# Attention scores on eight 32x64 tiles over four PSUM banks, with the mask written by ScalarE in two halves

**Trace summary.** One profiled execution on the slowest core, in us unless ns is written; L12 is line 12 of the kernel. 1 busy time (PEld: TensorE's weight loads), 2 busy tenths in 40 slices (PEclk: granted clock), 3 DMA queues, 4 the chain that ended last, 5 costly groups with the idle time before them and its releaser, 6 DMA issues.

```text
span 950.1 us, 33865 instructions
## 1 busy us (share of the span) xinstructions
PE 919.2 (97%) x13620; PEld 788.6 (83%) x13620; DVE 547.8 (58%) x1326; ACT 518.5 (55%) x1238; POOL 214.0 (23%) x333
## 2 busy tenths in 40 slices
PE   9788999999999999999999999999999999999896
PEld 5566888888878878878778887999999999999554
DVE  3765766766776766866766763333443344434456
ACT  1455665756756656666666653444444444444473
POOL 2021322222222232132231322111111111111242
PEclk9999999999999999999999999999999999999999
DMA  9630321321222222122221032121221100000005
GB/s 307 189 81 18 87 61 40 99 45 49 85 44 81 51 44 88 44 46 87 58 52 46 2 101 59 29 52 37 47 47 36 39 14 14 14 17 18 11 1 177
DMA packets 73309, 57.37 MB, mean 60 GB/s; under 512 B 42656, under 2 KB 57888, under 8 KB 73248
## 3 DMA queue, kind: packets, MB, share of 16 engines
q1 hardware_dynamic: 73248, 56.52, 22.6%
HBM read 35.39 MB, written 12.71 MB: 51 GB/s over the span
## 4 chain that ended last, share of the span: by engine, by line
PE 78%; DVE 9%; issue 4%; ACT 4%; POOL 0%; DVEq 0%; ACTq 0%; POOLq 0%
PE psum L474 31%; PE psum L1341 11%; PE psum L1350 8%; PE psum L1233 3%; PE psum L1203 3%; PE psum L1215 2%; PE psum L1196 2%; PE psum L1251 2%; PE psum L1361 2%; PE psum L1294 2%; PE psum L1297 2%; PE psum L1270 2%; PE psum L1303 1%; DVE arena L1535 1%; DVE arena L1529 1%
## 5 line engine op out<-in xcount | busy, mean ns | idle before, releaser
L474 PEld LDWEIGHTS psum<-arena 128*64 128x64 f32 x7728 | 289.9, 137 | 1.9 <-DVE arena L687 1.5
L474 PE MATMUL psum<-arena 128*64 128x64 f32 (+1 forms) x7728 | 290.9, 238 | 0.1
L1341 PE MATMUL psum<-arena 128*128 128x128 f32 x1024 | 122.6, 278 | 3.9 <-DVE arena L1574 2.0
L1341 PEld LDWEIGHTS psum<-arena 128*128 128x128 f32 x1024 | 116.7, 192 | 7.1 <-ACT arena L1724 2.3
L1350 PE MATMUL psum<-arena 128*128 128x256 f32 x512 | 118.8, 385 | 0.6 <-ACT arena L1742 0.6
L1350 PEld LDWEIGHTS psum<-arena 128*128 128x128 f32 x512 | 94.7, 190 | 13.5 <-ACT arena L1742 0.7
L1515 DVE TENSOR_REDUCE arena<-psum 128x16 f32<-128x1024 f32 x32 | 39.2, 1224 | 97.2 <-PE psum L1243 97.1
L1823 POOL TENSOR_TENSOR arena<-arena 128x256 f32<-128x256 f32 x32 | 23.4, 730 | 271.9 <-DVE arena L1552 271.9
L1742 ACT ACTIVATE arena<-psum,arena 128x128 f32<-128x128 f32 x256 | 71.8, 372 | 13.9 <-PE psum L1341 13.6
L810 ACT ACTIVATE arena<-psum 128x256 f32<-128x256 f32 x64 | 24.6, 384 | 100.4 <-PE psum L474 100.4
L667 DVE TENSOR_TENSOR arena<-arena 128x128 f32<-128x128 f32 x64 | 18.9, 296 | 86.6 <-ACT arena L810 86.6
(11 more groups left out here) (160 smaller groups left out, 1559.6 us busy)
## 6 DMA issues: line engine op xcount, KB each, us to landing
arena<-in_xT SPq DMA_DIRECT2D x16, 512.0 KB, 3.9
vw_dram<-arena SPq DMA_DIRECT2D x32, 256.0 KB, 3.7
arena<-vw_dram SPq DMA_DIRECT2D x64, 128.0 KB, 2.7
arena<-arena SPq DMA_DIRECT2D x64, 64.0 KB, 2.4
arena<-in_x_nat SPq DMA_DIRECT2D x8, 512.0 KB, 3.9
arena<-arena SPq DMA_DIRECT2D x128, 32.0 KB, 2.9
arena<-taps_dram SPq DMA_DIRECT2D x16, 256.0 KB, 3.5
out<-arena SPq DMA_DIRECT2D x16, 256.0 KB, 3.0
```

The costliest lines, as they stand in the source:

```text
L474: x = mm(psum[COLS * c:COLS * c + COLS, bank, at:at + n], w[:, COLS * c:COLS * c + COLS], src, start=False, stop=stop, skip_group_check=True)
L1341: x = mm(psum[:, 6 + half, j * P:(j + 1) * P], w1[:, k, f * P:(f + 1) * P], x1T[:, k, :], start=k == 0, stop=k == 1)
```

**Old kernel.**

- median of 3 runs: 952.93 us (951.12 to 955.66)
- profiled execution, its own time: 951.93 us
- its span: 950.1 us
- TensorE busy: 919.2 us (97%)
- VectorE busy: 547.8 us (58%)
- ScalarE busy: 518.5 us (55%)
- GpSimd busy: 214.0 us (23%)
- granted TensorE clock: 0.999

**Computes.**

```python
q_is, k_is, v_is = _heads(z @ Wq + bq), _heads(z @ Wk_is + bk_is), _heads(z @ Wv_is + bv_is)   # 16 heads of 16
scores = jnp.einsum('bhqd,bhkd->bhqk', q_is, k_is) * scale
attn = jax.nn.softmax(scores + causal, axis=-1)
is_ctx = merge(jnp.einsum('bhqk,bhkd->bhqd', attn, v_is)) @ Wo_is + bo_is
g_tokens = (g @ Wg + bg).reshape(B, 4, D)
# cs_ctx: the same queries on 4 tokens of each batch (k_cs, v_cs), then @ Wo_cs + bo_cs
gate = jax.nn.sigmoid(jnp.concatenate([is_ctx, cs_ctx], -1) @ Wgate + bgate)
x1 = _ln(z + gate * cs_ctx + (1.0 - gate) * is_ctx, ln1_g, ln1_b)
ffn = jax.nn.gelu(x1 @ W1 + b1, approximate=False) @ W2 + b2
return _ln(x1 + ffn, ln2_g, ln2_b) @ Wout + bout
```

**Modification.** The scores become sixteen products of 32 rows (two heads), 64 queries and 128 columns, spread over banks 0, 1, 4 and 5 (256 columns of each). The mask is written by ScalarE in two pieces, `seed_mask` for banks 0 and 1 and `seed_late` for banks 4 and 5; maxima and subtraction are done in two pieces each. As banks 4 and 5 now hold scores too, the second key tile and the first value tile of the next chunk move ahead of `pv`, their copies move earlier, and the copies of the second value tile go ahead of `fuse`. The projection waits for the subtraction. In the first chunk the fold uses banks 3, 6 and 7.

```diff
-        k_bd = carve(KT, HG // 2, CN)
+        k_bd = carve(KT, 2, CN)
...
+        def fold_bank(c, r):
+            return 4 + r if since(c, 1) else (3, 6, 7, 3)[r]
...
             def query_tile(n, g, bank):
                 if since(n, 1):
                     pe.wait_ge(abias_done, PAIRS * n - 1)
+                    if g == 1:
+                        pe.wait_ge(v0_done, 4 * (n + 1))
...
+                pe.wait_ge(late_done, u + 1)
                 pe.wait_ge(seeded_done, u + 1)
                 apart(pe)
                 for g in range(KT):
-                    for r in range(2):
-                        rows = slice(64 * r, 64 * r + 64)
+                    for r in range(4):
+                        rows = slice(32 * r, 32 * r + 32)
                         for half in range(2):
                             b = 2 * p + half
-                            mm(s_ps[half * 64:half * 64 + 64, r, g * 256:(g + 1) * 256],
+                            mm(psum[half * 64:half * 64 + 64, (0, 1, 4, 5)[r], g * P:(g + 1) * P],
                                qT[rows, g, b * T:(b + 1) * T],
                                k_bd[rows, g, :, b * T:(b + 1) * T], start=False, stop=g == 1,
...
             def project(q, i):
...
                 pe.wait_ge(abias_done, u)
+                pe.wait_ge(sub_done, 2 * (min(u + 2, UNITS) if isinstance(u, int) else u + 2))
...
                     if p == 2 and not last:
                         key_tile(c + 1, 0)
+                        key_tile(c + 1, 1)
                     if p == 3 and not last:
-                        query_tile(c + 1, 0, 4)
+                        value_tile(c + 1, 0)
+                        query_tile(c + 1, 0, 5)
                         query_tile(c + 1, 1, 4)
...
-                dve.tensor_reduce(nmax, s3, AX.X, ALU.max).then_inc(nmax_done, 1)
+                for a in range(2):
+                    dve.tensor_reduce(nmax5[:, a], s5[a], AX.X, ALU.max).then_inc(nmax_done, 1)
...
-                tt(e3, s3, nmax.unsqueeze(2).broadcast_to([P, H, T]), ALU.subtract).then_inc(sub_done, 1)
+                for a in range(2):
+                    tt(e5[:, a], s5[a], nmax5[:, a].unsqueeze(3).broadcast_to([P, 2, 4, T]), ALU.subtract
+                       ).then_inc(sub_done, 1)
...
                     copy_pT(c, p)
+                    if p == 0:
+                        values(c)
...
                 if opens(c):
-                    if p == 0:
-                        values(c)
...
+            def seed_late(c, p):
+                u = PAIRS * c + p
+                last = not before(c, NCH - 1)
+                act.wait_ge(abias_done, u)
+                if p == 0:
+                    act.wait_ge(v0_done, 4 * (c + 1))
+                    act.wait_ge(v1_done, 4 * (c + 1))
+                if p == 1 and not last:
+                    act.wait_ge(vw_done[0], 2 * (c + 2))
+                if p == 2 and not last:
+                    act.wait_ge(kt_done, KT * (c + 2))
+                if p == 3:
+                    act.wait_ge(qt_done, KT * (c + 2))
+                seed_rest()
+
+            def seed_rest():
+                ac(psum[:, 4:6, 0:256].rearrange("p r (h k) -> p r h k", k=T),
+                   mask_f.unsqueeze(1).unsqueeze(1).broadcast_to([P, 2, 4, T]), ACT.Copy).then_inc(late_done, 1)
+
...
                     if p < 3 or not last:
                         seed_mask(PAIRS * c + p + 1)
+                    if p == 2 and not last:
+                        key_tile(c + 1, 1)
                     if not last or p == 0:
                         copy_context(c, p)
+                    if p < 3 or not last:
+                        seed_late(c, p)
```

More of the change, by code:

```diff
@@ L137, in col @@
             return cols[:, c:c + 1]
-        s_ps = psum[:, 0:2, :]
         pT_ps = psum[:, 0:2, :].rearrange("p a (b n) -> p (a b) n", n=P)
@@ L183, in cond_resid_kernel @@
         seeded_done = sem("seeded_done")
+        late_done = sem("late_done")
+        vw0_ps = sem("vw0_ps")
         kq_ps = sem("kq_ps")
@@ L1067, in spread_k @@
                 for h in range(HG):
-                    sp.dma_start(k_bd[diag_rows(h), :, h % 4, :], kT[diag_rows(h)]).then_inc(ld_kbd, 16)
+                    sp.dma_start(k_bd[diag_rows(h), :, h % 2, :], kT[diag_rows(h)]).then_inc(ld_kbd, 16)
             for dst, dram in key_loads:
@@ L1128, in condition @@
                         x = mm(psum[:, 5, g * 256:(g + 1) * 256], wkcs[:, k, g * P:(g + 1) * P], gtT[:, :, k, :],
-                               start=k == 0, stop=k == 1)
+                               start=g + k == 0, stop=k == 1, skip_group_check=True)
                 x.then_inc(kcs_ps, 1)
@@ L1148, in gate_constants @@
             def gate_constants():
+                pe.wait_ge(vw_done[1], 2)
                 for i, (w, b) in enumerate(((w_is, "bv_is"), (w_cs, "bv_cs"))):
@@ L1173, in fold_values @@
                 if not since(c, 1):
-                    pe.wait_ge(kcs_done, 2)
-                    pe.wait_ge(vcs_done, 1)
                     pe.wait_ge(pe_w, 2)
@@ L1185, in fold_values @@
                             tile = 32 * (2 * g + odd)
-                            x = mm(psum[tile:tile + 32, 4 + r, :], vcs_odd[rows, odd, g, :], w_cs[rows, g, :],
-                                   start=True, stop=True)
+                            x = mm(psum[tile:tile + 32, fold_bank(c, r), :], vcs_odd[rows, odd, g, :],
+                                   w_cs[rows, g, :], start=True, stop=True)
+                    if r == 2 and not since(c, 1):
+                        x.then_inc(vw0_ps, 1)
+                        pe.wait_ge(vw_done[0], 1)
                 x.then_inc(vw_ps, 1)
@@ L1201, in query_tile @@
                     pe.wait_ge(abias_done, PAIRS * n - 1)
+                    if g == 1:
+                        pe.wait_ge(v0_done, 4 * (n + 1))
                 for k in range(KT):
-                    x = mm(psum[:, bank + g, :], wq[:, k, g * P:(g + 1) * P], zT[:, k, :], start=k == 0, stop=k == 1)
+                    x = mm(psum[:, bank, :], wq[:, k, g * P:(g + 1) * P], zT[:, k, :], start=k == 0, stop=k == 1)
                 x.then_inc(kq_ps, 1)
@@ L1207, in value_tile @@
                 if not since(n, 1):
-                    pe.wait_ge(vw_done[0], i + 1)
+                    pe.wait_ge(sub_done, 2)
                 elif i == 1:
@@ L1211, in value_tile @@
                 else:
-                    pe.wait_ge(qt_done, KT * n + 1)
+                    pe.wait_ge(abias_done, PAIRS * n - 1)
                 for b in range(2):
@@ L1215, in value_tile @@
                         x = mm(psum[:, 4 + i, b * D:(b + 1) * D], zT[:, k, (2 * i + b) * P:(2 * i + b + 1) * P],
-                               wv[:, k, :], start=k == 0, stop=k == 1)
+                               wv[:, k, :], start=b + k == 0, stop=k == 1, skip_group_check=True)
                 x.then_inc(v_ps, 1)
@@ L1271, in pv @@
                                v_bd[:, 2 * p + half, 4 * g + j].rearrange("p h e -> p (h e)"),
-                               pT[:, 4 * (j // 2) + 2 * g + j % 2, half * 64:half * 64 + 64], start=True, stop=True)
+                               pT[:, 2 * j + g, half * 64:half * 64 + 64], start=True, stop=True)
                 x.then_inc(pv_ps, 1)
@@ L1294, in project @@
                     mm(psum[:, 4, 0:D], ctxT[:, k, :], w_is[:, k, 0:D], start=k == 0, stop=k == 1)
-                mm(psum[:, 4, D:2 * D], cs_pT, vw[:, i, 0:D], start=True, stop=True)
+                mm(psum[:, 4, D:2 * D], cs_pT, vw[:, i, 0:D], start=False, stop=True, skip_group_check=True)
                 for k in range(KT):
@@ L1373, in slot @@
                     fold_values(0)
-                    gate_constants()
                     value_tile(0, 0)
                     value_tile(0, 1)
+                    gate_constants()
                 if first_slot(c, p, 1):
@@ L1416, in slot @@
                     mark_banks(pe, 6)
[L1417 to L1421, removed]
             pe.wait_ge(thin_done, 1)
@@ L1430, in _ @@
             for g in range(KT):
-                query_tile(0, g, 6)
+                query_tile(0, g, 6 + g)
             pe.wait_ge(ld_cond, LD_COND)
@@ L1493, in fold_copy, with queries @@
                     dve.tensor_copy(vw_stage[:, r, :], psum[:, 4 + r, :]).then_inc(vw_done[0], 1)
-            def queries(n, bank):
+            def queries(n, banks):
                 dve.wait_ge(scores_ps, PAIRS * n)
@@ L1498, in queries @@
                     dve.wait_ge(kq_ps, 4 * n + 3 + g)
-                    ts(qT[:, g, :], psum[:, bank + g, :], col("bq", g), None, ALU.add).then_inc(qt_done, 1)
+                    ts(qT[:, g, :], psum[:, banks[g], :], col("bq", g), None, ALU.add).then_inc(qt_done, 1)
             def values(n):
@@ L1507, in values @@
                         dve.tensor_copy(dst, src).then_inc(v1_done, 1)
-            s3 = s_ps.rearrange("p g (h k) -> p (g h) k", k=T)
```

(42 more changed lines are left out.)

**Predicted.** TensorE, busy for 97% of the span, was taken as the bound. From 952.9 us, 14 us less for shorter scores and 3.5 us more for first-slot delays, filling slots about even, gave 942 us, range 935 to 948.

**After the run.** Change in run time: +0.91%.

The changed kernel took 964.16 us (median of 8 runs, 958.57 to 965.35) beside 953.01 us before: a ratio of 1.0091, with a 95% interval of 1.0072 to 1.0111. It is slower by 0.9% by that ratio, by 11 us by the medians, where 11 us less were forecast. Five of the eight runs lie between 964.08 and 965.35 us, at a mean TensorE clock of 0.985 to 0.987, and three between 958.57 and 960.23 us, at 0.989 to 0.991. The profile is of a run of 964.25 us.

The account below looks back on a forecast made before the run.

Parts of the forecast that it names:

- With the filling slots about even: Slots where the attention pipeline fills: forecast to come out about even, adding nothing to the sum.
- stand back to back: Attention stage: TensorE's matmuls were said to stand almost back to back, so a microsecond saved there shortens the end.
- its slack: Between softmax end (301.19 us) and transposes (301.95 us): room for two-piece maxima, subtraction and mask, some 0.1 us each.
- The scores take 0.65 us instead of 1.09: Scores of one pair of batches: sixteen 128-column products, eight side by side, put at 0.65 us, 0.44 us less.
- 14 us over 32 pairs: Whole attention stage: 0.44 us saved on each pair's scores, forecast as 14 us off the total over 32 pairs.
- The value copies ahead of the fuse step cost 0.4 to 0.5 us in each chunk's first slot: First slot of each chunk: later fuse and residual delay TensorE's transpose, 3 to 4 us in all over eight slots.
- The strongest other way named: Every slot: late-mask or second-subtraction waits of some 0.6 us, stalls of 19 us, about 958 us; chance of slower 0.04.

**Why the prediction was wrong.**

It forecast 942 us, 11 us less; the measured time is 964.16 us (median), beside 953.01 us for the kernel before: 11 us more.

**The main cause.** The changed kernel makes TensorE wait longer in the first five slots of the attention layer, while the software pipeline fills, and behind these waits its granted clock falls five times from full speed (2.4 GHz) to half (1.2 GHz), between 26 and 106 us. When all these waits were kept, but largely filled with surplus products (whose results are overwritten later), the clock stayed at 1.00 there and the kernel took 954.05 us instead of 964.16. In the profiled executions the stretch from the first slot's scores to the seventh's then took 100.78 us instead of 110.89; before the change it was 94.99 us. So some 10 us are the low clock and some 6 us the waits and the order, against 3.8 us gained after the fill.

**"With the filling slots about even": the step that failed.** This part of the sum was put at nothing, without a row of those slots behind it, and it was 15.9 us. In these slots TensorE's matmuls did not stand back to back even before the change (it waited up to 1.96 us at a time). The forecast read its slack from slots near 250 to 310 us. There a feed-forward product of 3.7 us stands between the scores and the projection, and the projection never waits for the subtraction. In the third slot there is no such product yet, so the projection met the new wait bare: 3.35 us. That one wait alone, put into the kernel before, lengthened its slot by 3.8 us and was followed by half clock there too. The late mask (the half for banks 4 and 5), which waits for the value copies in the first slot, held the second slot's scores by 1.39 us; the key and value products that used to stand just ahead of the scores had moved away, so the scores of the fourth and fifth slots waited 1.09 us each.

**"The scores take 0.65 us instead of 1.09": right.** They took 0.69 us, with the next product 0.62 us after their start. Tiles of 32 rows do run side by side (eight whole-array instructions of the same 128 columns take 1.05 us, these thirty-two 0.69), and they are not what lowers the clock: with the waits filled the clock stayed at 1.00 around them.

**"14 us over 32 pairs": mis-sized, as little of it reached the end.** After the fill the gain was 3.8 us. The second and third slot of a chunk kept 0.36 and 0.40 us each. The other two gave most of theirs back: the first slot is 0.17 us longer and the fourth only 0.18 us shorter.

**"The value copies ahead of the fuse step cost 0.4 to 0.5 us in each chunk's first slot": right in kind, about right in size.** The fuse started 2.2 us later relative to the value product. TensorE then waited 0.25 us for the residual in the first slot of a steady chunk (0.56 us at most), and the step to this transpose from the feed-forward product ahead of it grew from 3.68 to 4.09 us. Missed beside it: in the fourth slot the second query product must wait for the value copies to leave its bank (0.23 us), and in the first slot the transposed softmax is copied about 0.1 us later than the shorter scores would allow, as the maxima and the subtraction now come in two pieces; the product with the values waits for that copy, so this did not fit in slack.

**The strongest other way named was not the one.** It supposed a stall of 0.6 us in every slot, 19 us in all. Both waits that it named did come, the scores for the late mask and the projection for the subtraction, but only while the pipeline filled. The steady slots did not stall so; the loss sat in the first five slots out of 32.

Of the clock, the Trainium skill says, in "TensorE: Matmul & The Clock Gate", section "HAM oscillation — how this bites in real kernels", that a kernel whose bursts of products are parted by waits for a DMA finds its clock throttled again at the start of each burst. This case's trace agrees, with waits for VectorE and ScalarE in the place of the DMA: behind the 3.35 us wait, four instructions of the projection took 2.04 us, and in later slots 1.03 us at full clock.

What stays open is what decides whether the clock falls behind a given wait. In the first slot of the changed kernel it fell behind waits of 0.45 and 0.78 us; when only the first fold was changed, the wait of 0.78 us stood there without the other, and the clock stayed up. In the kernel before, waits of 1.90 and 1.96 us were not followed by a fall in the execution shown; in the profiled execution with only the first fold changed, waits of 1.91 and 1.96 us at the same places were, and the stretch from the first slot's scores to the seventh's took 98.51 us. So the 94.99 us above belong to an execution without a fall, and the 6 us for waits and order are counted from there.

**What to carry to other kernels.**

Judge a new wait slot by slot, and judge the slots in which the pipeline fills apart from the steady ones: the work that hides a wait in the steady state may not exist yet there. When an edit adds TensorE waits, read the granted clock of that stretch before counting microseconds of work; half clock cost more here (some 10 us) than the waits and the order (some 6 us). A kernel that is slower by waits can be tested cheaply with surplus products sized to the waits: if the time comes back, it was the clock.

**What the runs showed that was not expected.**

- The mean clock differs from one execution to the next even in the kernel before: in 38 runs of it beside the experiments it lay between 0.993 and 0.999, and the times with it between 957.96 and 950.79 us. The wait that a kernel always has is thus not always followed by a fall of the clock.
- A surplus product of 128 rows, 128 columns of weights and 64 moving columns took 0.23 us (two instructions), twice the estimate made from the rate of wider products: 26 of them took 6.02 us.
- Thirty surplus products put into the kernel before, near 30 to 75 us, went with TensorE waits of up to 1.79 us near 900 us for which the profile shows no releaser, and with 6.2 us more between the last scores and the end (410.7 against 404.5 us). Why is open; no run was made on it.
